# Plain fp32 products for the second projection's and second MLP's operands, symmetric ranks, and a new order of stages in a graph attention kernel

### What is the reference?

```python
out = relu(x @ mlp1_w + mlp1_b)                    # 256 -> 512
residual = out
h = out @ W_fc; f1 = h @ a[:512]; f2 = h @ a[512:] # first attention: no mask
out = elu(elu(softmax(leaky_relu(f1[:, None] + f2[None, :])) @ h)) + residual
out = relu(out @ mlp2_w + mlp2_b)                  # 512 -> 256
residual = out
h = out @ W_hand                                   # second attention: masked by adj
out = elu(elu(softmax(where(adj > 0, leaky_relu(...), -9e15)) @ h)) + residual
x = layernorm(x + relu(out))
```

### What does the change do?

- The second projection (`proj1`) and the second MLP (`mlp2`) multiply fp32 operands with one `matmul` each instead of three on split fp32r parts. The splits of weights (`split`), `o1_high`, `o1_low`, `g_high` and `g_low` are gone.
- `h1_evac` of the second half moves from VectorE to ScalarE (`h1_evac_b`).
- A rank compares each pair of nodes once, on VectorE (tile t against tiles t and above); TensorE counts the columns of the comparison (`below`), and the count is subtracted.
- All lists `body(i)` are in a new order and start at another point of the step, `range(-4, B)` instead of `range(-3, B)`. Weights and the adjacency are loaded later, behind the first loads of x.

```diff
 def proj1(b, t, a):
-    w.wait_ge(S["o1_lo"], NQ * b + q + 1)
+    w.wait_ge(S["o1_a"], NQ * b + q + 1)
+    w.wait_ge(S["o1_d"], NQ * b + q + 1)
 ...
     for k in range(KH):
-        mm = mm3(bank[a][:, 0:C], o1h[:, q % 2, k, n], o1l[:, q % 2, k, n],
-                 wfh[:, k, c], wfl[:, k, c], k == 0, k == KH - 1)
+        mm = nc.tensor.matmul(bank[a][:, 0:C], o1f[:, b % 2, k, t * P:(t + 1) * P], wff[:, k, c],
+                              start=k == 0, stop=k == KH - 1)
 def mlp2(b, q):
-    w.wait_ge(S["g_lo"], NQ * b + q + 1)
+    w.wait_ge(S["g_f"], NT * b + 2 * q + 2)
 ...
-            mm = mm3(bank[4 + q % 2][:, m * Q:(m + 1) * Q], w2h[:, k, c], w2l[:, k, c],
-                     gh[:, q % 2, k, :], gl[:, q % 2, k, :], k == 0, k == KH - 1)
+            mm = nc.tensor.matmul(bank[4 + q % 2][:, m * Q:(m + 1) * Q], w2f[:, k, c],
+                                  gf[:, q % 2, k, :], start=k == 0, stop=k == KH - 1)
+def below(b, t):
+    w.wait_ge(S["above_ready"], 2 * NT * b + 2 * t + 2)
+    if t == 0:
+        w.wait_ge(S["g_f"], NT * b)
+    for u in range(t, NT):
+        c = (t % 2) * N + (u - t) * P
+        mm = nc.tensor.matmul(bank[2][:, u:u + 1], above[:, c:c + P], ones1[:, :], start=t == 0 and u == 0,
+                              stop=True, skip_group_check=True)
+    mm.then_inc(S["pe_below"], 1)
 def rank(b, t):
-    dve.tensor_scalar(junk[:, d:N], f2row[:, d:N], f2, 0.0, ALU.is_gt, ALU.add,
-                      accum_out=rk[:, 0, t:t + 1]).then_inc(S["ranked"], 1)
-    if t > 0:
-        dve.tensor_scalar(junk[:, 0:d], f2row[:, 0:d], f2, 0.0, ALU.is_ge, ALU.add,
-                          accum_out=rk[:, 1, t:t + 1]).then_inc(S["ranked"], 1)
 ...
-    dve.scalar_tensor_tensor(junk[:, d:d + P], f2row[:, d:d + P], f2, tri[:, :],
-                             ALU.is_equal, ALU.mult, accum_out=rk[:, 2, t:t + 1]).then_inc(S["ranked"], 1)
+    w.wait_ge(S["pe_below"], NT * b + t - 1)
+    dve.scalar_tensor_tensor(above[:, c:c + P], f2row[:, d:d + P], f2, f(m_lt[:, :]),
+                             ALU.is_gt, ALU.mult, accum_out=rk[:, 0, t:t + 1]).then_inc(S["above_ready"], 1)
+    if t < NT - 1:
+        dve.tensor_scalar(above[:, c + P:c + N - d], f2row[:, d + P:N], f2, 0.0, ALU.is_gt, ALU.add,
+                          accum_out=rk[:, 1, t:t + 1]).then_inc(S["above_ready"], 1)
 ...
 # TensorE's list, the running sums and what stands between them, before: in body(i)
-    sums_u(i + 2, 0) proj2(i + 1, 0) sums_v(i + 2, 0) rest_u(i + 2, 0) ... sums_u(i + 2, 4) g2_spread(i + 1)
-    # next body: rest_v(i + 1, 3) ... rest_v(i + 1, 5) p_transpose(i, 0, 0) ... sums_v(i + 1, 7) agg(i, 0)
+    proj2(i + 2, 0) sums_u(i + 3, 0) sums_v(i + 3, 0) proj2(i + 2, 1) rest_u(i + 3, 0) ... g2_spread(i + 2)
+    rest_u(i + 3, 6) rest_v(i + 3, 6) sums_u(i + 3, 7) proj1(i + 4, 1, 0) sums_v(i + 3, 7) proj1(i + 4, 1, 1)
 ...
```

More of the change, by code:

```diff
@@ L138, in gnn_layer_kernel @@
         adjs = [t.bitcast(I32) for t in (xm[:, 0, :], xm[:, 1, :], pt[:, 0, :], pt[:, 1, :],
-                                         *(o1f[:, 1, m, :] for m in range(KH)))]
-        junkw = junk[:, :].bitcast(BF16)
+                                         *(got[:, m, 0:N] for m in range(4)))]
+        junkw = above[:, 0:H]
         pair = [ctx.enter_context(nc.psum_tensor(f"pair{i}", [P, 2, 512], F32)) for i in range(4)]
@@ new lines, in body @@
+                load_sorted(i + 3, 7)
+                load_sorted(i + 3, 1)
+                store_out(i + 1, 1)
+                load_res(i + 1, 3)
+                load_sorted(i + 3, 6)
+                load_sorted(i + 3, 2)
+                load_sorted(i + 3, 5)
+                load_sorted(i + 3, 3)
+                load_sorted(i + 3, 4)
+                store_v(i + 3, 0)
+                store_u(i + 3, 0)
+                store_v(i + 3, 1)
+                store_u(i + 3, 1)
+                store_v(i + 3, 2)
@@ L259, in _ @@
+                store_u(i + 3, 2)
+                store_u(i + 3, 3)
+                store_v(i + 3, 3)
+                store_out(i + 1, 2)
+                store_u(i + 3, 4)
+                store_v(i + 3, 4)
+                store_u(i + 3, 5)
+                load_x(i + 4, 3)
+                store_v(i + 3, 5)
+                store_v(i + 3, 6)
+                store_u(i + 3, 6)
+                store_u(i + 3, 7)
+                store_v(i + 3, 7)
             sp.dma_start(w1f[:, :, :], w1.rearrange("(k p) n -> p k n", p=P)).then_inc(S["ld_w0"], 16)
@@ L379, in mlp2 @@
                     return
-                w.wait_ge(S["g_lo"], NQ * b + q + 1)
+                if b == 0 and q == 0:
+                    w.wait_ge(S["ld_w2"], 16)
+                w.wait_ge(S["g_f"], NT * b + 2 * q + 2)
                 if q >= 2:
@@ L392, in proj2 @@
                     return
+                if b == 0 and t == 0:
+                    w.wait_ge(S["wl_done"], 5)
                 w.wait_ge(S["o2_f"], NQ * b + t // 2 + 1)
@@ new lines, in body @@
+                proj1(i + 3, 2, 0)
+                agg(i + 1, 0)
+                proj1(i + 3, 3, 0)
+                p_transpose(i + 1, 1, 0)
+                proj1(i + 3, 2, 1)
+                mlp1(i + 3, 3, 0)
+                g_transpose(i + 2, 0)
+                proj1(i + 3, 3, 1)
+                g_transpose(i + 2, 1)
+                p_transpose(i + 1, 1, 1)
+                mlp1(i + 3, 3, 1)
+                proj1(i + 3, 4, 0)
+                p_transpose(i + 1, 2, 0)
+                agg(i + 1, 1)
@@ new lines, in body @@
+                proj1(i + 3, 4, 1)
+                g_transpose(i + 2, 2)
+                proj1(i + 3, 5, 0)
+                p_transpose(i + 1, 2, 1)
+                g_transpose(i + 2, 3)
+                mlp2(i + 2, 0)
+                g_transpose(i + 2, 4)
+                proj1(i + 3, 5, 1)
+                p_transpose(i + 1, 3, 0)
+                proj1(i + 3, 6, 0)
+                g_transpose(i + 2, 5)
+                p_transpose(i + 1, 3, 1)
+                agg(i + 1, 2)
+                p_transpose(i + 1, 4, 0)
@@ new lines, in body @@
+                proj1(i + 3, 6, 1)
+                proj1(i + 3, 7, 0)
+                g_transpose(i + 2, 6)
+                proj1(i + 3, 7, 1)
+                p_transpose(i + 1, 4, 1)
+                mlp2(i + 2, 1)
+                f2_spread(i + 3)
+                g_transpose(i + 2, 7)
+                agg(i + 1, 3)
+                mlp1(i + 4, 0, 0)
+                below(i + 3, 0)
+                p_transpose(i + 1, 5, 0)
+                below(i + 3, 1)
+                mlp1(i + 4, 0, 1)
@@ new lines, in body @@
+                below(i + 3, 2)
+                p_transpose(i + 1, 5, 1)
+                below(i + 3, 3)
+                agg(i + 1, 4)
+                below(i + 3, 4)
+                p_transpose(i + 1, 6, 0)
+                below(i + 3, 5)
+                mlp1(i + 4, 1, 0)
+                below(i + 3, 6)
+                below(i + 3, 7)
+                p_transpose(i + 1, 6, 1)
+                agg(i + 1, 5)
+                mlp1(i + 4, 1, 1)
+                mlp2(i + 2, 2)
+                p_transpose(i + 1, 7, 0)
@@ new lines, in body @@
+                agg(i + 1, 6)
+                p_transpose(i + 1, 7, 1)
+                proj1(i + 4, 0, 0)
+                mlp2(i + 2, 3)
+                agg(i + 1, 7)
+                proj1(i + 4, 0, 1)
+                proj2(i + 2, 0)
+                sums_u(i + 3, 0)
+                sums_v(i + 3, 0)
+                proj2(i + 2, 1)
+                rest_u(i + 3, 0)
+                rest_v(i + 3, 0)
+                sums_u(i + 3, 1)
+                sums_v(i + 3, 1)
+                proj2(i + 2, 2)
@@ new lines, in body @@
+                rest_u(i + 3, 1)
+                proj2(i + 2, 3)
+                rest_v(i + 3, 1)
+                sums_u(i + 3, 2)
+                sums_v(i + 3, 2)
+                proj2(i + 2, 4)
+                rest_u(i + 3, 2)
+                rest_v(i + 3, 2)
+                sums_u(i + 3, 3)
+                sums_v(i + 3, 3)
+                proj2(i + 2, 5)
+                rest_u(i + 3, 3)
+                rest_v(i + 3, 3)
+                sums_u(i + 3, 4)
+                sums_v(i + 3, 4)
@@ new lines, in body @@
+                proj2(i + 2, 6)
+                rest_u(i + 3, 4)
+                rest_v(i + 3, 4)
+                sums_u(i + 3, 5)
+                sums_v(i + 3, 5)
+                proj2(i + 2, 7)
+                rest_u(i + 3, 5)
+                rest_v(i + 3, 5)
+                sums_u(i + 3, 6)
+                sums_v(i + 3, 6)
+                g2_spread(i + 2)
+                rest_u(i + 3, 6)
+                rest_v(i + 3, 6)
+                sums_u(i + 3, 7)
+                proj1(i + 4, 1, 0)
@@ L543, in _ @@
+                sums_v(i + 3, 7)
+                proj1(i + 4, 1, 1)
+                mlp1(i + 4, 2, 0)
             w.wait_ge(S["ld_w0"], 16)
-            w.wait_ge(S["consts"], 7)
-            w.wait_ge(S["wl_done"], 5)
-            for i in range(-3, B):
```

(220 more changed lines are left out.)

556 lines of the change are left out of this document (100 added, 456 removed).

### Where does the old version spend its time?

How to read it: one execution, slowest core, us unless ns; L and a number is a source line. 1 busy time by engine, 2 the same in 40 slices (tenths; PEclk the granted TensorE clock), 3 DMA queues, 4 the chain that set the end, 5 groups by cost and what they waited for, 6 DMA issues and landing times.

```text
span 2242.9 us, 37044 instructions
## 1 busy us (share of the span) xinstructions
PE 1913.8 (85%) x12160; PEld 1745.0 (78%) x12160; DVE 1791.7 (80%) x3905; ACT 1376.4 (61%) x2529; POOL 402.3 (18%) x426
## 2 busy tenths in 40 slices
PE   4586989989898999989899898989989898977765
PEld 3575888879787888978788897878879797876644
DVE  4456897979888788979889797888979798897754
ACT  1354766767576666757676666667666676666532
POOL 0111112122221212222220212222021222212100
PEclk9888999999999999999999999999999999989987
DMA  4252416143251614334160524425062433416100
GB/s 150 71 185 79 163 38 213 58 167 118 100 171 48 205 52 171 109 123 161 53 208 29 189 91 138 146 69 192 29 211 69 161 124 100 156 37 219 35 28 23
DMA packets 123329, 262.98 MB, mean 117 GB/s; under 512 B 13826, under 2 KB 30978, under 8 KB 123140
## 3 DMA queue, kind: packets, MB, share of 16 engines
q1 hardware_dynamic: 94468, 159.17, 20.8%
q0 software_dynamic: 28672, 101.47, 13.7%
HBM read 142.35 MB, written 118.23 MB: 116 GB/s over the span
## 4 chain that ended last, share of the span: by engine, by line
PE 46%; DVE 20%; DMA 13%; issue 11%; SPq 3%; POOL 3%; ACT 3%; POOLq 0%; DVEq 0%; ACTq 0%
PE pair L437 10%; PE pair L282 6%; PE pair L284 6%; PE pair L283 6%; DVE junk L605 5%; PE pair L300 5%; DMA sums<-share 4%; DVE junk L608 3%; DMA got<-sums,idx 3%; PE pair L425 3%; POOL sorted_rows L1206 3%; DMA out<-vb 3%; PE pair L373 3%; PE pair L332 2%; DVE xm L708 2%
## 5 line engine op out<-in xcount | busy, mean ns | idle before, releaser
L437 PE MATMUL pair<-h,pt 128*128 128x256 f32 x2048 | 518.5, 411 | 0.0
L437 PEld LDWEIGHTS pair<-h,pt 128*128 128x128 f32 x2048 | 418.6, 210 | 64.3
L282 PE MATMUL pair<-wfh,o1h 128*128 128x258 f32 x1024 | 312.7, 305 | 9.0 <-ACT rows L952 5.8
L300 PE MATMUL pair<-xf,w1f 128*128 128x256 f32 x1024 | 250.1, 392 | 63.4 <-DMA xf<-in_xT 25.1
L283 PE MATMUL pair<-wfl,o1h 128*128 128x258 f32 x1024 | 290.0, 283 | 0.0
L284 PE MATMUL pair<-wfh,o1l 128*128 128x258 f32 x1024 | 289.7, 283 | 0.0
L300 PEld LDWEIGHTS pair<-xf,w1f 128*128 128x128 f32 x1024 | 192.0, 196 | 90.8 <-issue 67.6
L1216 POOL DMA_INDIRECT got<-sums,idx x128 | 143.3, 1120 | 648.9 <-DMA sums<-share 430.0
L425 PE MATMUL pair<-ident,xm 128*128 128x128 f32 x1024 | 160.2, 280 | 62.6 <-ACT xm L1058 55.5
L282 PEld LDWEIGHTS pair<-wfh,o1h 128*128 128x128 f32 x1024 | 194.9, 190 | 12.3 <-issue 10.5
L1206 POOL DMA_INDIRECT sorted_rows<-rows,idx x128 | 144.6, 1130 | 314.7 <-DVE idx L622 279.9
(11 more groups left out here) (125 smaller groups left out, 4722.1 us busy)
## 6 DMA issues: line engine op xcount, KB each, us to landing
sums<-share SPq DMA_DIRECT2D x256, 258.0 KB, 2.7
rows<-sorted_rows SPq DMA_DIRECT2D x128, 258.0 KB, 4.1
xf<-in_xT SPq DMA_DIRECT2D x64, 256.0 KB, 3.9
vb<-in_x SPq DMA_DIRECT2D x64, 256.0 KB, 2.8
out<-vb SPq DMA_DIRECT2D x64, 256.0 KB, 2.7
o1f<-in_adj SPq DMA_DIRECT2D x4, 512.0 KB, 12.0
sorted_rows<-rows,idx POOLq DMA_INDIRECT x128, 3.1
got<-sums,idx POOLq DMA_INDIRECT x128, 5.1
```

Source lines behind the costliest of these rows:

```text
L282: nc.tensor.matmul(dst, ah_, bh_, start=start, stop=False)
L300: mm = nc.tensor.matmul(bank[h][:, (m % 2) * Q:(m % 2 + 1) * Q], w1f[:, k, c], xf[:, q % 2, k, :], start=k == 0, stop=k == KF - 1)
L437: mm = nc.tensor.matmul(bank[7][:, 0:O], pt[:, t % 2, c * P:(c + 1) * P], h2[:, c, 0:O], start=c == 0, stop=c == NT - 1)
```

### What were the times without the change?

| what | value |
|---|---|
| median of 3 runs | 2239.21 us (2235.78 to 2248.29) |
| profiled execution, its own time | 2244.61 us |
| its span | 2242.9 us |
| TensorE (PE) busy | 1913.8 us, 85% of the span |
| VectorE (DVE) busy | 1791.7 us, 80% |
| ScalarE (ACT) busy | 1376.4 us, 61% |
| mean granted clock of TensorE | 0.948 |
| DVE, low parts (both line 554) | 78.0 us and 78.0 us, 64 instructions each |
| ACT, high parts (lines 944 and 1025) | 67.2 us and 67.7 us, 64 each |
| DVE, half of the evacuation of h1 (line 578) | 53.6 us, 128 instructions |
| ACT, the other half (line 952) | 48.2 us, 128 instructions |
| DVE, ranks (lines 605, 608, 613) | 262 us in all: 103.7, 83.1 and 45.0 us, and 30.3 us of reading the accumulators |

### What happened to the run time?

New time over old: 0.938, so faster.

The changed kernel takes 2103.8 us (median of 4 runs, 2099.94 to 2107.57) against 2242.81 us (4 runs) before it: a ratio of 0.938, 95% interval 0.935 to 0.942.

What follows compares the result with a forecast made beforehand. TensorE was taken to bound the steady part: about 124 us of work and 4 or 5 us idle gave about 128 us a batch, 2048 us for 16, plus about 165 us for filling: 2210 us, range 2145 to 2280 us.

Steps and rivals of the forecast that it cites:

- shorter work on VectorE and ScalarE: Per batch, VectorE was to fall from 111 to about 90 us; ScalarE was to lose 8.4 us and gain 3.
- idle time: TensorE's waits in a batch, 12 us: about two thirds were expected to go, leaving 4 or 5 us.
- TensorE's work: TensorE's busy time in a steady batch, forecast to rise from about 117 to about 124 us.
- filling and draining: Time outside the 16 batches: about 179 us before, about 165 us expected with x loaded ahead of the adjacency.
- a slightly higher clock with steadier work: TensorE's granted clock, 0.97 before, was expected to rise slightly; no size was given.
- additions: Per batch on TensorE: plain products about 6 us, column counts 2 to 3 us, less some 2 us of operand changes.
- The way to the other side: TensorE waits for ScalarE's evacuations at the running sums: idle near 9 us a batch, 2290 us; chance of slower 0.28.

### Why was the prediction wrong?

The forecast was 2210 us (2145 to 2280), 1.3% faster; the kernel took 2103.8 us, 6% faster. The direction was right: shorter work on VectorE and ScalarE was to cut TensorE's idle time, and it did. Three terms of the sum were too large: TensorE's work (124 us a batch, measured 120.8), its idle time (4 or 5 us, measured 1.1), and filling and draining (165 us, measured 146.5). The first two make a batch of 122.0 us in place of 128, which is 96 us over 16 batches.

**The main cause.** Before, TensorE ran dry in one stretch of every batch, while VectorE worked off some 16 us of ranks, and the copy of the transposed attention matrix and the logits that TensorE needed stood behind them in VectorE's list: 6.75 of 25 us idle there, and a clock of 0.70 to 0.84 around it. In the changed kernel TensorE is busy for 19.88 of 20 us in that stretch at a clock of 1.00. Over a batch its idle time fell from 11.9 to 1.1 us, which outweighs that its work grew from 117.4 to 120.8 us; 129.3 us a batch became 122.0, and 16 batches of that are 117 of the 145 us.

**It took three parts together.** With the three-pass ranks put back into the new kernel, the ratio to the kernel before was 0.969 in place of 0.938; with the split operands put back, 0.974; with ranks and plain products but the old order, 1.007. Plain products alone in the old order were slower than before, 1.023, and symmetric ranks alone were faster, 0.976. The order decides how much of the freed VectorE time reaches TensorE: with plain products alone the copy and the last logits stayed behind the ranks, and TensorE waited 3.11 and 4.28 us there with VectorE less busy. In the new lists nearly any time on VectorE and ScalarE counts: 16 split operations a batch that nothing reads took the changed kernel from a ratio of 0.938 to 0.976 (2193.94 us).

The Trainium skill, "TensorE: Matmul & The Clock Gate", section "Architectural detail: the array is 16× 32×32, not 1× 128×128", says that the queues of ScalarE and VectorE keep strict order. The trace agrees: before, the copy that TensorE waited for started 8.1 us after its input was done (1088.3 to 1096.41 us), at its place in the list.

**TensorE's work: the step that failed first.** It was put at 117 us plus 7, about 124 us a batch, and "a slightly higher clock with steadier work" was given no worth in the sum. The 117 us were right (117.4). So were the additions, nearly: a group of the second projection went from 1.53 to 1.74 us in the median (16 a batch, +3.4 us), a quarter of the second MLP from 2.98 to 3.45 us (4 a batch, +1.9), the column counts cost 1.1 us. Together 6.4 us, which would make 123.8; 120.8 were measured. By this reckoning, an estimate, some 3 us of the old 117.4 were the low clock, and went with the gaps. It fits that in the one batch read closely the two groups behind the two waits took 5.14 and 5.05 us in place of 3.46, 3.3 us more together. The reckoning is good to 1 or 2 us: with the unread splits added, the same matmuls read as 122.2 us busy in place of 120.8, at a clock of 1.00 in both. The mean granted clock of 0.97 gave the size beforehand (3% of 117 us is 3.5 us); stretches of 5 us show where it lay (0.84, 0.82, 0.70, and 0.96 to 1.00 elsewhere).

The same page of the Trainium skill, section "What's actually happening", gives the clock two levels, 1.2 and 2.4 GHz, the lower one after idle time. The trace agrees: behind a wait of 3.20 us, sixteen records took 5.05 us in a stretch of granted clock 0.70, part of it at the lower level, and 3.46 us where TensorE had been busy.

**Idle time: the second step.** Two thirds of 12 us were expected to go, leaving 4 or 5; 1.1 was left. The forecast looked at VectorE's total, did not ask what stood ahead of each wait, and gave the new order a way to lose but none to win. Without the new order the lighter operations did less than forecast: with ranks and plain products in the old order idle time fell to 7.5 us, and at 2264.85 us the kernel was no faster than before. That the forecast had the right direction is thus in part luck: the new order, to which it gave no gain, made the difference. The total does not give it: with all three new operations in the old order VectorE has 92.6 us of work a batch, as in the changed kernel (92.5), and TensorE is idle for 10.6 us, some of it for the moved evacuation.

**Filling and draining: the third.** 179 us were read before and 165 expected, 14 us less, by loading x ahead of the adjacency. By the span less 16 batches they were 174.2 and 146.5 us, 27.7 less. The start itself gave little: the first matmul started at 11.68 in place of 25.11 us, but VectorE then waited for the adjacency until 40.35 us and TensorE for 10.11 us behind it, and the first copy of the f2 row, which comes once in a batch, started only 4.0 us earlier. More came in the first two intervals between these copies, 203.0 in place of 236.3 us, which is 18.6 us beyond what two steady batches save; the second of them took 108.7 to 116.0 us in the four kernels with the new order and 123.5 to 131.4 us in the five with the old one. From the last copy to the end it was 236.9 in place of 249.2 us.

**The way to the other side** was that the running sums, now in one block, would keep TensorE waiting for evacuations, 9 us a batch and 2290 us. It did not come: from 300 to 1800 us the only waits of TensorE that are listed are 5.8 and 5.8 us, for rows that VectorE scales, and none is for an evacuation.

What stays open: how much of the step from 1.007 to 0.938 is the order itself and how much the moved evacuation and the loads, which were not run apart in the new order; what the new order is worth with the old operations; how the loss from the unread splits divides between VectorE and ScalarE; and whether other places for the splits would lose less.

### What carries over to other kernels?

Before pricing a change on an engine that is not the bottleneck, find the few microseconds in each step where the bottleneck engine runs dry and read, in the other engine's list, what stands ahead of the instruction that it waits for: time freed elsewhere in that list buys little (plain products in the old order: 1.5 us less idle time a batch, against 5.2 us more work, ratio 1.023), and the same change in an order that keeps the bottleneck fed bought 3.7%. Test lighter operations in the new order as well as in the old, since one that loses in the old can win in the new. If the gaps are to go, price the old work at full clock: the mean granted clock gives the size, stretches as short as the gaps show the place.

### What did the runs show of the hardware?

- One-column bf16 matmuls with a fresh 128x128 operand each are cheap: eight of them took 0.20 us from start to start (1011.65 to 1011.85 us in the changed kernel), 0.025 us each. The forecast had taken 0.09 us of a 128-column fp32 transpose as the measure for them; the trace before has about 0.11 us for such a transpose (four in 0.44 us, 1105.91 to 1106.35 us).

```profile
1011.65 0.34 PE L335 MATMUL pair<-ones,above 128*128 128x1 bf16 x8
1011.85 0.64 PE L440 MATMUL pair<-ident,xm 128*128 128x128 f32 x4
```

- The clock's share: two gaps of about 3 us in a batch of 129 us went with stretches of 5 us at a granted clock of 0.70 to 0.84 behind them. In the reckoning above that is some 3 us a batch, beside 6.75 us of idle time in the same 25 us. In the changed kernel the clock was 1.00 over 13 batches.
